# A decoder block with routed experts: the mask product moved to VectorE, with narrower rows and shorter rank and values steps

## What was changed

The mask product moves from GpSimd to VectorE and reads the byte mask without a conversion. Rows hold the whole value once (66 floats in place of 130); the split into a high and a low part is done by VectorE when an expert tile has been loaded. Rank adds the earlier picks by products on TensorE rather than by a chain on GpSimd. The values step loses its second product, the diagonal is done for two sequences at a time and right after the scores, the streaming products are gone, and the orders of TensorE, ScalarE, VectorE and GpSimd in a body are shifted to suit. In the first expert steps the first tile goes down a step earlier.

```diff
-    ROW = 2 * D + 2
+    ROW = D + 2
...
-            wait(sp, rows_sent, 128 * NG)
             wait(sp, table_ready, 1)
...
-            def mask_cast(g):
-                pool.tensor_copy(adj_f[:], adj_sb[:]).then_inc(adj_ready, 1)
-            def mask_product(g):
-                wait(pool, transposed_w, g)
-                pool.tensor_tensor(weighted, rel_sb, adj_f, ALU.mult).then_inc(weighed, 1)
...
             def route(g):                                      # GpSimd
-                pool.tensor_copy(picked_before[:, 0, :], picked_all[:]).then_inc(before_chain, 1)
-                for b in range(1, GB):
-                    wait(pool, before_chain, g * GB + b)
-                    pool.tensor_tensor(picked_before[:, b, :], picked_before[:, b - 1, :], picked[:, b - 1, :],
-                                       ALU.add).then_inc(before_chain, 1)
+                pool.tensor_tensor(picked_pair[:], picked[:, 0:2, :], picked[:, 2:4, :], ALU.add)
+                pool.tensor_tensor(picked_sum[:], picked_pair[:, 0, :], picked_pair[:, 1, :], ALU.add)
+                pool.tensor_tensor(picked_all[:], picked_all[:], picked_sum[:], ALU.add).then_inc(before_ready, 1)
...
             def fill(g):                                       # GpSimd
-                pool.tensor_copy(rows[:, :, :, 0:D], high)
-                pool.tensor_tensor(rows[:, :, :, D:2 * D], y2[:].unsqueeze(1).broadcast_to([P, 2, GB, D]), high,
-                                   ALU.subtract)
+                pool.tensor_copy(rows[:, :, :, 0:D], y2[:].unsqueeze(1).broadcast_to([P, 2, GB, D]))
...
             def body(g):                                       # GpSimd
-                    one_hots(g + 2)
-                    mask_cast(g + 2)
-                    fill(g - 2)
-                    mask_product(g + 2)
                     send(g - 2, 0, 4)
                     send(g - 2, 4, 8)
-                    route(g - 1)
                     mask_own(g + 2)
+                    fill(g - 1)
+                    route(g - 1)
+                    one_hots(g + 3)
...
             def values(g, b):                                  # TensorE
-                both_parts(ps_g[par][:, 0:2 * P], parts_t[:, b, :], 2, lambda w: w, True)
-                both_parts(ps_g[par][0:HALF, 2 * P:3 * P], parts_t[:, b, HALF:P], 2, ..., False)\
-                    .then_inc(v_psum[par], 1)
+                both_parts(ps_g[par][:, 0:2 * P], parts_t[:, b, :], 2, lambda w: w, True).then_inc(v_psum[par], 1)
             def diagonal(g):
-                for b in range(GB):
+                for p in range(NP):
                     for c in range(2):
-                        last = mm(ps_pt[0:HALF, b * H + 4 * c:b * H + 4 * c + 4], qk_prod[:, c, b, :],
-                                  head_sum[:], start=(b + c == 0))
+                        last = mm(ps_pt[:, p * H + 4 * c:p * H + 4 * c + 4],
+                                  qk_prod[:, c, 2 * p:2 * p + 2, :].rearrange("p b t -> p (b t)"), head_sum[:],
+                                  start=(p + c == 0))
-            def keep_streaming(g, n):
-                wait(pe, diag_ready, g + 1)
-                for _ in range(n):
-                    mm(ps_pt[:], ident_b[:], causal[:])
             def rank(g):
-                wait(pe, before_ready, g + 1)
+                wait(pe, before_ready, g)
+                at = ps_g1[:, 384:384 + GB * NE]
+                mm(at, before[:], picked[:].rearrange("p b e -> p (b e)"))
+                mm(at, ones_b[:], picked_all[:].unsqueeze(1).broadcast_to([P, GB, NE]), start=False)
+                for b in range(GB - 1):
+                    last = mm(at[:, (b + 1) * NE:], ones_b[:],
+                              picked[:, b, :].unsqueeze(1).broadcast_to([P, GB - 1 - b, NE]), start=False)
...
             def body(g):                                       # TensorE, first half
                 scores(g, 0)
+                diagonal(g)
                 values(g, 0)
                 values(g, 1)
-                diagonal(g)
-                values(g, 2)
                     project_out(g - 1, 1)
+                values(g, 2)
+                    tok_embed(g + 1)
+                values(g, 3)
                     tok_weighted(g + 1)
-                values(g, 3)
-                keep_streaming(g, 2)
+                scores(g, 1)
                     tok_neighbors(g + 1)
-                scores(g, 1)
-                keep_streaming(g, 2)
+                turn_probs(g, 0)
                     gate_y(g - 1)
-                turn_probs(g, 0)
+                turn_probs(g, 1)
                     gate(g - 1)
-                turn_probs(g, 1)
...
             def round_(i, first=False, last=False):            # TensorE, experts
+                    if first and q < 2:
+                        up(i, q, experts[q])
+                        turn(i, q + 1)
+                        if q == 0:
+                            turn_hidden(i, 0)
+                        else:
+                            down(i, 0, experts[0])
+                        continue
...
+            def mask_product(g):                               # VectorE
+                wait(dve, pair_loaded, (g + 1) * 64)
+                wait(dve, transposed_w, g)
+                dve.tensor_tensor(
+                    weighted[:].rearrange("p b (two t) -> p b two t", two=2),
+                    rel_sb[:].rearrange("p b (t two) -> p b two t", two=2),
+                    adj_sb[:].rearrange("p b (t two) -> p b two t", two=2), ALU.mult).then_inc(weighed, 1)
...
-            def gate_split(g):
-                dve.tensor_scalar(y2_high[:].bitcast(U32), y2[:].bitcast(U32), HIGH_BITS, None, ALU.bitwise_and)
...
             def body(g):                                       # VectorE, end of the body
                     products(g + 1, 0)
                     products(g + 1, 1)
+                    mask_product(g + 2)
                     diagonal(g + 1)
...
+            def take_rows(i, q):                               # VectorE, experts
+                wait(dve, x_loaded[q], (i + 1) * 64)
+                wait(dve, *ago(xt_psum, i, q, 2))
+                whole, high = x_rows[:, q, :, 0:D], x_parts[:, q % 2, :, 0, :]
+                dve.tensor_scalar(high.bitcast(U32), whole.bitcast(U32), HIGH_BITS, None, ALU.bitwise_and)
+                dve.tensor_tensor(x_parts[:, q % 2, :, 1, :], whole, high, ALU.subtract).then_inc(x_split, 1)
+                dve.tensor_copy(ends[:, q, :, :], x_rows[:, q, :, D:ROW]).then_inc(ends_ready, 1)
```

More of the change, by code:

```diff
@@ L61, in lm_tower_kernel @@
         ps_g = [ps_g0, ps_g1]
+        n_rows = NE * (REG + P)
+        sorted_rows = sorted_rows.rearrange("r c -> (r c)")[0:n_rows * ROW].rearrange("(r c) -> r c", c=ROW)
         ident = sb("ident", [P, P])
@@ L169, in lm_tower_kernel @@
         picked = sb("picked", [P, GB, NE], BF16)
-        picked_before = sb("picked_before", [P, GB, NE], BF16)
+        picked_pair = sb("picked_pair", [P, 2, NE], BF16)
+        picked_sum = sb("picked_sum", [P, NE], BF16)
         picked_all = sb("picked_all", [P, NE], BF16)
@@ L254, in lm_tower_kernel @@
                 "z_step", "zn_ready", "zt_psum", "zt_ready", "wo_psum", "h2_ready"))
-        y2_split, y_high, parts_psum, parts_ready = (sem(n) for n in (
-            "y2_split", "y_high", "parts_psum", "parts_ready"))
+        y_high, parts_psum, parts_ready = (sem(n) for n in ("y_high", "parts_psum", "parts_ready"))
         y2_ready, y2_psum, y2t_ready, gate_psum, pick_step, gap_ready, ex_ready = (sem(n) for n in (
@@ L368, in load_rows @@
                                                min_val=0, max_val=RADIX * RADIX - 1)
+                        if isinstance(i, int) and q + v == 0:
+                            wait(sp, rows_sent, 128 * NG)
                         for w in range(2):
@@ L571, in _ @@
             body(2)
-            with pool.Fori(3, NG - 2) as g:
+            with pool.Fori(3, NG - 3) as g:
                 body(g)
+            body(NG - 3)
             body(NG - 2)
             body(NG - 1)
-            fill(NG - 2)
             send(NG - 2, 0, 4)
             send(NG - 2, 4, 8)
-            route(NG - 1)
             fill(NG - 1)
@@ L848, in _ @@
             key_query()
-            tok_embed(1)
             pe.wait_ge(dve_const, KEY_AT)
             turn_y(0)
+            keys(0, 0)
             keys(0, 1)
-            keys(0, 0)
+            even_qk(0, 0)
             even_qk(0, 1)
-            even_qk(0, 0)
             pe.wait_ge(dve_const, WO_AT)
@@ L901, in body @@
                 if there(g, 1):
+                    keys(g + 1, 0)
                     keys(g + 1, 1)
-                    keys(g + 1, 0)
                 turn_z(g, 1)
                 if there(g, 1):
+                    even_qk(g + 1, 0)
                     even_qk(g + 1, 1)
-                    even_qk(g + 1, 0)
             body(0)
             body(1)
-            with pe.Fori(2, NG - 2) as g:
```

(92 more changed lines are left out.)

83 lines of the change are left out of this document (27 added, 56 removed).

## What the kernel has to compute

```python
mask = adj_mat & ~eye
weighted = where(mask, rel_dist, 0)                  # adj_mat: bytes, rel_dist: float32
neighbor_feats = einsum('bij,bjd->bid', weighted, neighbor_embed[ids]) * w_rd
h = concat([atom_embed[ids], neighbor_feats]) @ w1 + b1
h = silu(layernorm(h) * gamma + beta) @ w2 + b2
# attention; query i sees the odd j < i, and itself
y = layernorm(h); q, k, v = y @ W_Q + b_Q, y @ W_K + b_K, y @ W_V + b_V
allowed = (j < i) & (j % 2 == 1) | (i == j)
h = h + softmax(where(allowed, q @ k.T * scale, -inf)) @ v @ W_O + b_O
# experts
y = layernorm(h); probs = softmax(y @ gate_w + gate_b); top 2, renormalised
hidden = silu(y @ w1[e]) * (y @ w2[e]); out = sum over picks of p * (hidden @ w3[e])
return h + out
```

## Baseline

| | |
|---|---|
| median of 3 runs | 770.78 us (768.18 to 771.92) |
| profiled execution, its own time | 767.37 us |
| its span in the profile | 765.6 us |
| TensorE busy | 596.9 us (78%) |
| VectorE busy | 418.7 us (55%) |
| ScalarE busy | 352.0 us (46%) |
| GpSimd busy | 416.4 us (54%) |
| mean granted TensorE clock | 0.884 of full speed |
| TensorE busy, 60 to 300 us (attention loop) | 216.06 of 240 us, clock 0.96 |
| TensorE busy, 520 to 700 us (mostly experts) | 131.67 of 180 us, clock 0.84 |
| GpSimd busy, 520 to 700 us | 118.86 of 180 us |

### Its profile

The page is one execution under the profiler, slowest core; times in us unless marked ns, Lnnn a source line. Parts: engine busy times, 40 slices in busy tenths (PEclk is TensorE's granted clock), DMA queues, the critical chain, the costliest instruction groups (busy, mean ns, idle before and its releaser), DMA issues.

```text
span 765.6 us, 15709 instructions
## 1 busy us (share of the span) xinstructions
PE 596.9 (78%) x4088; PEld 469.4 (61%) x4089; DVE 418.7 (55%) x1025; ACT 352.0 (46%) x850; POOL 416.4 (54%) x535
## 2 busy tenths in 40 slices
PE   3689899898898998989999999861388888889300
PEld 2467677677676776776777777640267667767200
DVE  4665686776866877768668667654022222222105
ACT  1366575574664754755746657520143343343100
POOL 6521364643834645457447372536057777777750
PEclk9799999999999998998989889985599899899755
DMA  4921020110110110201102000003233333331029
GB/s 89 185 54 25 5 57 12 44 55 0 56 43 12 56 26 30 55 1 56 49 7 56 10 32 15 30 11 91 64 81 91 91 91 88 88 92 32 27 66 283
DMA packets 72786, 43.19 MB, mean 56 GB/s; under 512 B 30966, under 2 KB 65782, under 8 KB 72758
## 3 DMA queue, kind: packets, MB, share of 16 engines
q1 hardware_dynamic: 61846, 28.91, 16.2%
q0 software_dynamic: 8704, 13.26, 5.3%
q10 hardware_dynamic: 2208, 0.68, 0.4%
HBM read 25.35 MB, written 17.47 MB: 56 GB/s over the span
## 4 chain that ended last, share of the span: by engine, by line
PE 53%; DVE 13%; issue 12%; POOL 12%; SPq 4%; DMA 3%; ACT 1%; POOLq 1%; DVEq 0%; ACTq 0%
PE bank L600 22%; PE ps_z L600 13%; PE ps_scores L600 9%; POOL expert_out L590 6%; PE bank L779 2%; SPq L372 2%; PE bank L944 2%; PE bank L801 2%; POOL picked_before L516 2%; POOL picked_before L513 1%; PE bank L964 1%; DVE parts_t L1455 1%; DMA ew_high<-expert_out 1%; PE bank L666 1%; PE bank L643 1%
## 5 line engine op out<-in xcount | busy, mean ns | idle before, releaser
L590 POOL DMA_INDIRECT expert_out<-y_rows,ends x144 | 137.9, 958 | 65.7 <-issue 40.6
L546 POOL DMA_INDIRECT sorted_rows<-rows,slot_u x128 | 125.4, 980 | 45.3 <-issue 39.1
L416 POOL TENSOR_TENSOR weighted<-rel_sb,adj_f 128x512 f32<-128x512 f32 x16 | 24.1, 1505 | 133.1 <-PE bank L643 132.9
L600 PE MATMUL ps_z<-v_odd,probs_t 128*128 128x66 f32 x512 | 68.7, 279 | 0.3
L600 PEld LDWEIGHTS ps_z<-v_odd,probs_t 128*128 128x128 f32 x512 | 65.1, 199 | 2.5 <-issue 0.8
L944 PE MATMUL bank<-ident,pads 128*128 128x128 f32 x144 | 26.3, 313 | 34.9 <-DMA pads<-sorted_rows 18.6
L600 PE MATMUL bank<-ew_sb,probs 128*128 x288 | 44.4, 295 | 7.3 <-ACT probs L1273 5.7
L600 PEld LDWEIGHTS bank<-ew_sb,probs 128*128 128x128 f32 x288 | 39.2, 202 | 15.8 <-issue 15.1
L1145 ACT ACTIVATE probs_t<-bank 128x512 f32<-128x512 f32 x64 | 38.1, 595 | 20.6 <-PE bank L779 19.5
L1748 DVE TENSOR_TENSOR y_rows<-bank,ends 128x256 f32<-128x256 f32 x36 | 15.3, 425 | 57.6 <-PE bank L600 57.6
L600 PE MATMUL ps_z<-pv_even,ident 64*64 64x264 f32 x128 | 43.9, 424 | 0.0
(11 more groups left out here) (257 smaller groups left out, 1622.2 us busy)
## 6 DMA issues: line engine op xcount, KB each, us to landing
pads<-sorted_rows SPq DMA_DIRECT2D x144, 65.0 KB
rel_sb<-_fside_BSS_rel_dist_dram SPq DMA_DIRECT2D x32, 128.0 KB
ids_sb<-in_x_dram SPq DMA_DIRECT2D x16, 200.0 KB
expert_out<-y_rows,ends POOLq DMA_INDIRECT x144, 2.2
ew<-in_L_ffn_w_dram SPq DMA_DIRECT2D x4, 512.0 KB, 10.9
sorted_rows<-rows,slot_u POOLq DMA_INDIRECT x128
ew<-expert_out SPq DMA_DIRECT2D x4, 512.0 KB
ew_high<-expert_out SPq DMA_DIRECT2D x4, 512.0 KB
```

Source lines behind the costliest of these rows:

```text
L416: pool.tensor_tensor(weighted[:].rearrange("p b (two t) -> p b two t", two=2), rel_sb[:].rearrange("p b (t two) -> p b two t", two=2), adj ...
L546: pool.indirect_dma_start(sorted_rows, bass.IndirectOffsetOnAxis(ap=slot_u[:, k, b:b + 1], axis=0), rows[:, k, b, :], None).then_inc(rows_ ...
L590: pool.indirect_dma_start(expert_out, bass.IndirectOffsetOnAxis(ap=ends[:, q, u, 1:2].bitcast(U32), axis=0), y_rows[:, q, u, :], None).the ...
L600: return pe.matmul(out, lhsT, rhs, start=start, stop=stop, skip_group_check=True)
```

## Forecast, written ahead of the run

TensorE, nine tenths busy, and the softmax chain were taken to govern the attention loop, GpSimd's scatters the expert stage. Savings of 19, 3 and about 3 us, less 1, gave about -24, to 747 us, range 730 to 768.

## Timing with the edit

Run time went up by 0.85%.

The changed kernel takes 779.09 us (median of 20 runs, 770.02 to 785.83) where the kernel of before takes 770.87 us in as many. The ratio is 1.0085, with a 95% interval of 1.006 to 1.0111: slower by a little under one per cent; it compares the faster executions of both kernels alone, since some executions of either came out more than 1.5% above its fastest. Behind that small number stand two large ones of opposite sign.

What follows compares the result with a forecast made beforehand.

Steps and rivals of the forecast that it cites:

- the streaming products: Attention loop: four streaming products go from TensorE; the later pair, 0.60 us, held up the next transpose.
- The expert stage was said to be bound by GpSimd's scatters: Expert stage: 144 scatters of 958 ns with 0.3 us of issue between them, 181 us, untouched by the change.
- the split to cost 1 us: Expert stage: the split now on VectorE takes 1 us back from the roughly 3 us gained by starting sooner.
- The strongest way to end slower: Attention loop: GpSimd's former work stretches VectorE's operations, clock drops; 1.3 us lost a group, about 787 us; slower 0.12.
- The attention loop was to lose 1.2 us a group: Attention loop, sixteen groups of about 29.6 us: row maximum about 1 us earlier, 1.2 us off each, 19 us.
- the earlier diagonal: Attention group: diagonal right after the scores, its 1.09 us halved; VectorE had idled 2.33 us for it.
- the shorter values step: Attention loop: the second values product goes, about 0.15 us a sequence, 0.6 a group.
- The move of the mask product itself: Attention loop: VectorE gets the mask product, 0.7 to 1.2 us, ahead of the diagonal copy where it waited anyway.
- The transition: Serial routing and row scatters between attention and experts: 3 us saved by fill and rank; 5 us kept with the expert start.
- a shorter fill: Transition: the fill shrinks from 0.61 + 1.27 us to one copy; with rank, 3 us.
- a rank that doesn't wait for GpSimd: Transition: rank no longer waits for GpSimd; with the shorter fill, 3 us.
- an earlier first tile: Start of the expert stage: first tile weighed one step earlier, starting the 181 us chain about 3 us sooner.

Runs made afterwards that it cites:

- beside the one-hot: Changed kernel with GpSimd's one-hot comparison put back right behind the eight scatters of a group, two groups ahead: 771.87 us in one run.

## Review

### Why the prediction was wrong

The forecast was 747 us: 19 us off the attention loop, 5 us at the transition, the expert stage untouched. Measured were 779.09 us against 770.87: 39 us off the loop, 6 off the transition, 53 us added to the expert stage.

**The main cause of the outcome is the split of the expert rows into a high and a low part, moved onto VectorE inside the expert loop, one place too late in its list.** It made TensorE's turn of the next rows wait for the hidden product of this step, about 1.5 us in each step (39.3 us in 26 steps). With those gaps TensorE was granted half of its clock, 1.2 GHz and not 2.4, for most of the stage (a mean of 0.55 from 560 to 700 us, 0.93 before); a step then took 6.5 to 7 us where GpSimd's four scatters take 5.06, and the stage grew from 180.6 to 233.8 us. With the split placed one step earlier and nothing else moved, the changed kernel took 727.6 us and the stage 183.4. With the narrow rows and this split put alone into the kernel of before, the stage took 232.0 us and the kernel 786.6.

**The expert stage was said to be bound by GpSimd's scatters, 181 us that nothing in the change touches, and the split to cost 1 us.** This step failed, by 53 us. The 181 us were right, and so was it that the scatters stayed as they were. But a stage has the longest of its loops as its bound, and only the present bound was priced; the other loop had room before, since TensorE's steps took 4.1 us there where the scatters did not hold them. The two split operations are 0.3 and 0.4 us, off the bound as long as one counts busy time; what counted was that they stood between two steps of TensorE. And that loop was not priced at either clock: with the split in it, a step round TensorE, ScalarE and VectorE is 5.05 us at full clock, just the scatters' time, and 6.5 to 7 us at half. That the clock makes most of the loss, and not the wait, was shown by adding five products a step, which nothing reads, into the wait: the dependence stayed, TensorE had more work, and the kernel fell from 779.1 to 745.4 us, with most steps at 5.07 us. That is 33 of the stage's 53 us; the other 20 stand in steps of 5.6 to 7.4 us around one dip of the clock in each round of six, and were not traced further.

The Trainium skill, page "TensorE: Matmul & The Clock Gate", section "What's actually happening", says that the throttled clock is the default state and that activity releases it. The traces agree in direction: with the wait filled the stage had 0.96, unfilled 0.50 to 0.81 in stretches of 10 us and 0.50 throughout its last 130 us. They do not give a simple rule: with the split one step earlier, a stretch from 640 to 650 us with waits of 1.4 to 1.7 us in its steps ran at 1.00.

**The strongest way to end slower** was said to be GpSimd's work stretching small VectorE operations in the attention loop, with a clock that drops there without the streaming products. The clock was the right mechanism in the wrong place. Without those products the loop had a clock of 1.00, more than the 0.94 of before (150 to 420 us); so had the kernel of before with narrow rows, which keeps them, so they neither helped nor hurt there. It was the expert stage, where nothing was said to change for TensorE, that lost it.

**The attention loop was to lose 1.2 us a group, from the earlier diagonal, the shorter values step and the streaming products.** The direction held, the size and the reasons did not: 3.1 us off each of eleven like groups (30.46 to 27.32 us), and the kernel of before with narrow rows alone, which has none of the three, already takes 27.41. From that kernel to the changed one TensorE's busy time in a full-clock group fell by 1.7 us (26.0 to 24.3), and the group by 0.1 us. The wait for the diagonal was taken to lie on the path because VectorE idled 2.3 us there. It did fall, to 1.1 us, but the kernel with narrow rows has the short group with the late diagonal. The diagonal was also not halved (1.05 us against 1.09): the products are half as many with weights of twice the columns.

What shortened the loop is the narrow rows: put alone into the kernel of before, with the shorter fill, no cut on VectorE and smaller scatters, they give nearly the whole gain (27.41 us against 27.32). GpSimd's subtraction is half of it: with that subtraction alone left out the kernel of before took 753.1 us against 771.3, and a group 28.9 us in the mean, 28.0 at full clock in place of 29.0. By what path is not shown. A likely one: in the kernel of before GpSimd's conversion, copy and subtraction ran beside VectorE's small slot and weight operations, and a conversion of 8 columns took 1.46 us there (1379 ns in the mean, 172 in the changed kernel). In that kernel's timeline:

```profile
389.37 1.46 DVE L1626 CAST slot_u<-slot_f 128x8 uint32<-128x8 f32 x1
...
391.14 0.92 DVE L1596 TENSOR_TENSOR wt<-wt,ex 128x4 f32<-128x4 f32 x1
```
```profile
389.64 0.60 POOL L410 CAST adj_f<-adj_sb 128x512 f32<-128x512 uint8 x1
390.19 0.60 POOL L528 COPY rows<-y_high 128x512 f32<-128x512 f32 x1
390.78 1.26 POOL L529 TENSOR_TENSOR rows<-y,y_high 128x512 f32<-128x512 f32 x1
```

Behind them VectorE's next product feeds TensorE, which waited for it (16.0 us in 12 waits from 60 to 460 us, 5.8 in 10 without the subtraction). But the stretch of such operations is no measure of the loop: the slot product, the conversion and this weight product together take 1.37 us without the subtraction and 1.65 with narrow rows, whose group is the shorter by 0.6 us; and a VectorE product stretched by 0.4 us beside the one-hot went with a group 0.45 us shorter. The prediction saw such contention, in a slot product of 0.77 us, but only as a cost that the change might add; the kernel of before was already paying it. The Trainium skill, page "SBUF — State Buffer", section "SBUF: two separate sides", says that VectorE and GpSimd share a pair of ports and that whichever starts first holds it for its whole instruction while the other waits; of VectorE's operations it names those in a two-port mode, and those with two inputs in SBUF where GpSimd's reads SBUF. The traces agree in kind: the conversion ends at 390.83 us, 0.04 us after GpSimd's copy, the weight product at 392.06, 0.02 us after its subtraction, and both take 0.2 us where GpSimd is idle.

**The move of the mask product itself.** It was priced at 0.7 to 1.2 us of VectorE and measured 0.68, and in this kernel's order it is worth more than it costs. With the conversion and the product put back on GpSimd behind the scatters, and all else as in the changed kernel, a group took 29.38 us and the kernel 800.5. That is the price of this placement: the kernel of before with narrow rows has the mask on GpSimd elsewhere in its list and 27.41 us. Full-clock groups took 28.03 us, 0.7 above the changed kernel's, which is 8 us over the eleven groups; the rest, some 15 us, is five groups of 30.4 to 31.9 us with a dip of the clock. Whether VectorE's stretched choice of experts causes either was not tested.

**The transition**, forecast at 5 us less by a shorter fill, a rank that doesn't wait for GpSimd and an earlier first tile, came out at 5.7 (70.1 to 64.4 us). The direction and the sum held; the terms were not measured one by one. The shorter fill does not show by itself: with narrow rows alone, which have it and the split on VectorE, the transition took 71.7 us, and without GpSimd's subtraction 70.8. The gain came with the rank or the earlier first tile, which those kernels lack; which of them, no run parts. In the four other kernels that have both it was 65.4 to 68.1 us, so the close agreement of 5.7 with 5 is partly luck.

### What to carry to other kernels

When work is moved off one engine, ask behind which operation it will stand in the other engine's list, and draw the loop through all engines that this closes; its time at either clock, and not the moved operation's own, is to be compared with the present bound. An operation that prepares the next step's input belongs ahead of those that wait for this step's results: here that one place in the list was worth 51 us. A fifth to spare on TensorE (steps of 4.1 us against 5.06 here) does not make a stage safe that another engine bounds: with a gap of about 1.5 us in every step it fell to half clock here and took the bound over.

Before products are taken off a busy TensorE, look what small VectorE operations do while GpSimd works in SBUF. A conversion of eight columns took 1.4 us here in place of 0.17. Then leave GpSimd's operation out for a test and time the loop, since the length of the stretched operation did not tell what the loop would gain.

### What the runs showed of the hardware

- TensorE can be busy three quarters of the time and stay at half clock for long: in the changed kernel it was busy 139 of 180 us at a mean clock of 0.58, and at 0.50 without a break from 610 to 740 us, with a gap of about 1.5 us in every step of 6.5 to 7. Before 610 us the clock came back in part twice (0.81 from 580 to 590 us) and fell again; after it, it stayed down until the work ended. That the long step at half clock keeps the gap, and the gap the half clock, is a reading of this and was not tested. At full clock the same dependence gave steps of 5.05 us.
- A gap of this size does not always go with the half clock: with the split one step earlier the turn waited 1.4 to 1.7 us from 639 to 650 us, in steps of 5.0 us, at a clock of 1.00.
- Adding work to TensorE made a kernel faster by 34 us, and the same trick (the streaming products) made no difference that shows in the attention loop, which ran at 1.00 (150 to 420 us) without them in the changed kernel, and with them in the kernel of before with narrow rows.
- How often the clock dips differs from run to run: the 20 runs of the changed kernel lie between 770.02 us (mean clock 0.832) and 785.83 us (0.794), and the lower clock goes with the longer time in the main.
- Eight products of 64 columns of weights and four of 128, each of 4 columns of fp32 data, took 1.09 and 1.05 us: in this form the columns of weights counted, not the number of products.
